# A depthwise convolution on sixteen 32 by 32 squares of TensorE, and token maxima taken over the blocks ahead of one transpose

### Which function is being tuned?

```
def act_quant(x):
    scale = 127.0 / clip(max(abs(x), axis=-1), 1e-05)
    return clip(round(x * scale), -128, 127) / scale
def weight_quant(w):
    scale = 1.0 / clip(mean(abs(w)), 1e-05)
    return clip(round(w * scale), -1, 1) / scale
def bit_linear(x, w):
    return act_quant(x) @ weight_quant(w).T

x = x + attention(layernorm(x))          # 16 heads of 16, scores squared, causal
x = x + gelu(n @ ctx.T) * (n @ ctx.T) @ ctx     # n = layernorm(x)
h = bit_linear(layernorm(x), w1)         # 512 x 1024
h = conv1d over tokens (3 taps, one filter per channel) + conv_b
x = x + bit_linear(silu(h), w2)          # the scale needs max |silu(h)| of each token
```

### What does the change do?

The convolution is cut into 32 by 32 squares. A call takes four blocks; each block has a bank, and its four groups of 32 channels go to four squares that are shifted by the block's number, so that sixteen squares are in use. The rows of `w_down` are loaded in the shifted order, in seven transfers in place of one, and the last step of quantising `w_up` is one instruction in place of three, since `w_up` is no longer swapped. Silu takes four banks in one instruction. For the tiles 0, 1 and 2 VectorE takes the maxima over the eight blocks first (`hidden_peaks`), TensorE transposes the one 128 by 128 result, and VectorE reduces it; tile 3 keeps `hidden_rows`. Waits that an earlier one covers are dropped. The order of the calls is new on every engine.

```diff
-    CALLS = (((0, 1, 2, 3), (4, 5, 6, 7)), ...)
+    SIDE = 4
+    BY_PEAKS = (0, 1, 2)
...
-        diags = sb("diags", [P, NF, 3, Q])
+        diags = sb("diags", [P, NF, 3, ROWS])
...
             def silu(w, c, bank):
...
-                act.activation(act_out[:, fs[0]:fs[-1] + 1:2, a:e], bank_view(bank, w, c, b),
-                               ACT.Silu).then_inc(silu_ready, 1)
+                act.activation(act_out[:, SIDE * c:SIDE * (c + 1), a:e],
+                               psum[:, bank:bank + SIDE, 0:e - a], ACT.Silu).then_inc(silu_ready, 1)
...
+            def hidden_peaks(t):
+                dve.wait_ge(silu_ready, 2 * min(t + 2, T))
+                dve.tensor_reduce(peaks[:, t, :], act_out[:, :, t * P:(t + 1) * P].rearrange("p f t -> p t f"), AX.X,
+                                  ALU.max, apply_absolute_value=True).then_inc(peaks_ready, 1)
+
+            def token_max(t, bank):
+                dve.wait_ge(peaks_in_psum, t + 1)
+                dve.tensor_reduce(mx4[:, t, 1:2], psum[:, bank, 0:P], AX.X, ALU.max).then_inc(token_max_ready, 1)
...
-            def convolve(w, c, banks, *after):
+            def convolve(w, c, bank, *after):
...
+                for b in range(SIDE):
+                    for row in range(0, P, ROWS):
+                        col = (row + b * ROWS) % P
+                        pe.matmul(psum[col:col + ROWS, bank + b, 0:e - a], cb_rows[row:row + ROWS, row:row + ROWS],
+                                  picker[row:row + ROWS, SIDE * c + b, 0:e - a],
+                                  start=True, stop=False, skip_group_check=True)
+                for tap in range(3):
+                    for b in range(SIDE):
+                        for row in range(0, P, ROWS):
+                            col = (row + b * ROWS) % P
+                            ins = pe.matmul(psum[col:col + ROWS, bank + b, 0:e - a],
+                                            diags[row:row + ROWS, SIDE * c + b, tap, :],
+                                            hs[row:row + ROWS, SIDE * c + b, a + tap:e + tap],
+                                            start=False, stop=(tap == 2), skip_group_check=True)
                 ins.then_inc(conv_in_psum, 1)
 
+            def peaks_transpose(t, bank, *after):
+                pe.wait_ge(peaks_ready, t + 1)
+                free(*after)
+                pe.transpose(psum[:, bank, 0:P], peaks[:, t, :], ident[:, :]).then_inc(peaks_in_psum, 1)
...
+            convolve(2, 0, 0)
+            peaks_transpose(0, 7)
+            convolve(2, 1, 0, (silu_ready, 5))
+            xqT_transpose(3, 7)
+            spread_hidden_scales(0, 6)
+            keep_warm(2, 7, ones, (xqT_ready, 4))
+            ffn_up(3, 0, 7)
+            ffn_up(3, 1, 0)
+            peaks_transpose(1, 1)
+            convolve(3, 0, 4, (s2B_ready, 1))
+            keep_warm(2, 0, ones, (hs_ready, 8))
+            spread_hidden_scales(1, 0)
+            convolve(3, 1, 4, (silu_ready, 7))
+            hidden_rows(3, 0, 0, (s2B_ready, 2))
+            ffn_down(0, 0, 1)
+            keep_warm(4, 4, ones, (silu_ready, 8))
+            peaks_transpose(2, 4)
+            hidden_rows(3, 1, 5)
...
```

More of the change, by code:

```diff
@@ L179, in decoder_layer @@
         SUMS = [(t, j) for t in range(T) for j in range(t + 1)]
-        CONVOLVED = [(w, c) for w in range(T) for c in range(len(CALLS[w]))]
-        SILUS = [(w, c, b) for w, c in CONVOLVED for b in range(2)]
+        MAXIMA = [(t, h) for t in range(T) for h in range(2) if h or t not in BY_PEAKS]
+        BY_ROWS = [(t, h) for t, h in MAXIMA if t not in BY_PEAKS]
         UPS = [(t, u) for t in range(T) for u in range(UP_PARTS[t])]
@@ L238, in _ @@
             sp.dma_start(cw[:, :, :], conv_w).then_inc(conv_loaded, 16)
-            sp.dma_start(cw_swapped[0:Q, :, :], conv_w[Q:P]).then_inc(conv_loaded, 16)
-            sp.dma_start(cw_swapped[Q:P, :, :], conv_w[0:Q]).then_inc(conv_loaded, 16)
             sp.dma_start(cb[:, :], conv_b).then_inc(conv_loaded, 16)
-            sp.dma_start(w_raw[:, KD * F:2 * KD * F].rearrange("p (f n) -> p f n", f=NF),
-                         w_down.rearrange("(f p) n -> p f n", p=P)).then_inc(raw_loaded[1], 16)
+            for b in range(SIDE):
+                for a, e in ((0, P - b * ROWS), (P - b * ROWS, P)):
+                    if a < e:
+                        to = (a + b * ROWS) % P
+                        sp.dma_start(w_raw[to:to + e - a, KD * F:2 * KD * F]
+                                     .rearrange("p (f n) -> p f n", f=NF)[:, b::SIDE, :],
+                                     w_down.rearrange("(f p) n -> p f n", p=P)[a:e, b::SIDE, :]).then_inc(raw_loaded[1], 16)
             for t in range(T):
@@ L344, in _ @@
             mask(0, 1)
+            mask(1, 0)
             tap_diagonals(0)
+            mask(1, 1)
             tap_diagonals(1)
+            cast_identity()
+            split_bias()
             tap_diagonals(2)
+            eps_group(2)
             tap_diagonals(3)
[L349 to L354, removed]
             mask(2, 0)
             mask(2, 1)
-            split_bias()
             rstd(1, 0)
             rstd(1, 1)
+            tap_diagonals(4)
             mask(3, 0)
             mask(3, 1)
+            tap_diagonals(5)
             rstd(1, 2)
             rstd(2, 0)
+            tap_diagonals(6)
+            rstd(1, 3)
             rstd(2, 1)
-            rstd(1, 3)
+            tap_diagonals(7)
             rstd(2, 2)
@@ L489, in _ @@
-            v_copy(0, 7)
-            v_copy(1, 6)
+            xn1T_copy(3, 5)
+            k_copy(2, 4)
             square(1, 0, 0)
             square(1, 0, 1)
-            sum_weights(1)
             square(2, 2, 0)
+            v_copy(1, 4)
             square(2, 2, 1)
-            oT_copy(0, 7)
-            oT_copy(1, 5)
+            oT_copy(0, 6)
+            oT_copy(1, 7)
             square(2, 0, 0)
             square(2, 0, 1)
+            k_copy(3, 4)
             onT_copy(0, 7)
-            onT_copy(1, 5)
@@ L516, in _ @@
             square(3, 1, 0)
             square(3, 1, 1)
-            xn2T_copy(1, 6)
+            onT_copy(2, 4)
+            v_copy(3, 5)
+            gelu(0, 1, 6)
+            square(3, 2, 0)
+            xn2T_copy(1, 5)
+            square(3, 2, 1)
+            oT_copy(3, 7)
+            sum_weights(1)
+            bias_rows_copy(4)
+            onT_copy(3, 7)
+            gelu(1, 0, 6)
+            gelu(1, 1, 4)
+            xn2T_copy(2, 7)
             scale_weights(1)
-            square(3, 2, 0)
@@ L555, in _ @@
[L555 to L559, removed]
+            gelu(3, 0, 7)
+            xqT_copy(1, 6)
+            gelu(3, 1, 4)
+            silu(0, 0, 0)
+            silu(0, 1, 0)
+            round_rows(2)
+            silu(1, 0, 0)
+            xqT_copy(2, 7)
+            silu(1, 1, 0)
+            silu(2, 0, 0)
+            round_rows(3)
+            silu(2, 1, 0)
+            xqT_copy(3, 7)
@@ L561, in _ @@
+            s2B_copy(0, 6)
+            silu(3, 0, 4)
+            s2B_copy(1, 0)
+            silu(3, 1, 4)
+            s2B_copy(2, 4)
+            s2B_copy(3, 4)
         @block.vector
@@ L568, in build_head_mask, with build_ident32 @@
                                   AX.XY, ALU.add).then_inc(mask_ready, 1)
+            def build_ident32():
+                dve.wait_ge(consts_ready, 3)
+                dve.tensor_reduce(ident32[:, :], ident[:, :].rearrange("p (b j) -> p j b", b=SIDE),
+                                  AX.X, ALU.add).then_inc(eye32_ready, 1)
             def build_eps():
@@ L645, in floor_up @@
             def floor_up():
-                src = w_part.rearrange("p (k g e h c) -> p k g e h c", k=KD, e=2, h=2, c=Q)
-                dst = w_up_q[:, :, :].rearrange("p k (g e h c) -> p k g e h c", e=2, h=2, c=Q)
                 dve.wait_ge(quantise_up, 2)
[L650 to L656, removed]
+                dve.tensor_scalar(w_up_q[:, :, :].rearrange("p k n -> p (k n)"), w_part, -1.0, None,
+                                  ALU.max).then_inc(quantise_up, 1)
             def floor_down():
@@ L774, in _ @@
             norm(0, 0)
+            build_head_mask()
+            norm(0, 1)
             stats(0, 2)
@@ L792, in _ @@
             divide(0, 7)
-            invert_denominator(1, 5)
-            divide(1, 5)
-            add_attention(0, 5)
+            invert_denominator(1, 6)
+            divide(1, 6)
+            scale_weights(0)
+            cap_weights(0)
+            add_attention(0, 7)
             stats(1, 0)
-            add_attention(1, 4)
             moments(1, 0)
+            norm(1, 0)
+            invert_denominator(2, 7)
+            divide(2, 7)
+            add_attention(1, 6)
             stats(1, 1)
             moments(1, 1)
-            weight_mean(1, 4)
-            norm(1, 0)
             norm(1, 1)
-            invert_denominator(2, 5)
-            divide(2, 5)
             gate(0, 0, 7)
-            gate(0, 1, 4)
+            floor_up()
+            gate(0, 1, 6)
```

(243 more changed lines are left out.)

245 lines of the change are left out of this document (61 added, 184 removed).

### What does the profiler show before the change?

One profiled execution on the slowest core, in us unless ns is written; L12 is line 12 of the kernel. 1 busy time (PEld: TensorE's weight loads), 2 busy tenths in 40 slices (PEclk: granted clock), 3 DMA queues, 4 the chain that ended last, 5 costly groups with the idle time before them and its releaser, 6 DMA issues.

```text
span 99.0 us, 3275 instructions; the slowest of 8 cores (98.1 to 99.0 us)
## 1 busy us (share of the span) xinstructions
PE 92.4 (93%) x1373; PEld 78.7 (79%) x1373; DVE 58.4 (59%) x152; ACT 49.4 (50%) x93; POOL 28.1 (28%) x61
## 2 busy tenths in 40 slices
PE   5967997999999999999999999999999999999970
PEld 5957986869878678797779889889899887899850
DVE  1333738595304073041497478984496959799981
ACT  2323375659987855788974633026956160320100
POOL 6648426089996022700250001220020000000000
PEclk9999999999999999999999999999999999999999
DMA  0899997910000000000000000000000000001102
GB/s 11 219 177 275 355 315 205 306 65 0 7 0 0 0 7 3 0 7 3 0 7 0 0 0 7 0 7 0 0 7 0 7 0 0 7 0 53 60 3 106
DMA packets 4799, 5.49 MB, mean 55 GB/s; under 512 B 688, under 2 KB 4272, under 8 KB 4784
## 3 DMA queue, kind: packets, MB, share of 16 engines
q1 hardware_dynamic: 4240, 4.75, 15.6%
q10 hardware_dynamic: 544, 0.52, 2.5%
HBM read 4.75 MB, written 0.52 MB: 53 GB/s over the span
## 4 chain that ended last, share of the span: by engine, by line
PE 73%; DMA 11%; DVE 8%; issue 3%; SPq 2%
PE psum L924 22%; DMA act_out<-w_up 11%; PE psum L1093 11%; PE psum L973 10%; PE psum L992 10%; PE psum L1037 7%; PE psum L1102 3%; DVE act_out L751 3%; PE psum L929 2%; PE psum L1001 2%; PE psum L1084 2%; PE psum L1117 2%; DVE mx L730 2%; DVE xn L764 1%; SPq L227 1%
## 5 line engine op out<-in xcount | busy, mean ns | idle before, releaser
L395 ACT ACTIVATE A<-psum 128x1024 f32<-128x1024 f32 x20 | 19.4, 1021 | 8.3 <-PE psum L973 8.3
L258 POOL TENSOR_TENSOR rs<-mv,neg_half 128x1 f32<-128x1 f32 x12 | 7.6, 634 | 33.8 <-DVE mv L593 33.7
L973 PE MATMUL psum<-qT,kT 32*128 32x256 f32 x160 | 11.5, 400 | 0.7 <-DVE qT L613 0.7
L1093 PE MATMUL psum<-hs,diags 64*64 64x128 f32 (+2 forms) x384 | 12.0, 269 | 0.0
L935 PE MATMUL psum<-ones 128*128 128x128 f32 x64 | 10.6, 328 | 1.2 <-POOL ones L320 1.2
L935 PEld LDWEIGHTS psum<-ones 128*128 128x128 f32 x64 | 9.9, 240 | 1.2 <-POOL ones L320 1.2
L1093 PEld LDWEIGHTS psum<-hs,diags 64*64 64x64 f32 x384 | 10.5, 133 | 0.0
L992 PE MATMUL psum<-A,V 128*32 128x128 f32 x320 | 10.2, 275 | 0.0
L269 POOL TENSOR_SCALAR_AFFINE_SELECT A<-A 128x1024 f32<-128x1024 f32 x8 | 8.6, 1099 | 5.4 <-ACT A L395 5.4
L992 PEld LDWEIGHTS psum<-A,V 128*32 128x32 f32 x320 | 8.3, 110 | 2.1 <-issue 2.0
L973 PEld LDWEIGHTS psum<-qT,kT 32*128 32x128 f32 x160 | 7.2, 184 | 2.9 <-issue 1.7
(11 more groups left out here) (110 smaller groups left out, 148.4 us busy)
## 6 DMA issues: line engine op xcount, KB each, us to landing
act_out<-w_up SPq DMA_DIRECT2D x1, 1024.0 KB, 11.3
act_out<-w_down SPq DMA_DIRECT2D x1, 1024.0 KB, 10.1
wqk_raw<-w_qk ACTq DMA_DIRECT2D x2, 256.0 KB, 5.7
ctxT<-ctx_cols SPq DMA_DIRECT2D x1, 512.0 KB, 9.9
ctxR<-ctx_rows SPq DMA_DIRECT2D x1, 512.0 KB, 12.2
out<-xn SPq DMA_DIRECT2D x4, 128.0 KB, 1.7
x_in<-x SPq DMA_DIRECT2D x2, 128.0 KB, 4.0
x_in<-x SPq DMA_DIRECT2D x1, 256.0 KB, 7.4
```

Of the source, the lines that this page charges most:

```text
L258: pool.tensor_tensor(rs[n][:, t:t + 1], mv[n][:, t, 1:2], neg_half[:, t:t + 1], ALU.pow).then_inc(rstd_ready[n], 1)
L395: act.activation(A[:, c % RING, 2 * h:2 * h + 2, :, :, :].rearrange("p r m e n -> p (r m e n)"), psum[:, 2 * h:2 * h + 2, :].rearrange("p ...
L973: ins = pe.matmul(psum[:, r, m * 2 * P:(m + 1) * 2 * P], kT[row:row + ROWS, j, m, :], qT[row:row + ROWS, t, m, :, :].rearrange("p e t -> p ...
L1093: ins = pe.matmul(bank_view(bank, w, c, b)[col:col + Q, n, :], diags[row:row + Q, f, tap, :], hs[row:row + Q, f, a + tap:e + tap], start=F ...
```

### How long did it take before?

| what | value |
|---|---|
| median of 3 runs | 103.36 us (101.11 to 103.49) |
| profiled execution, its own time | 100.86 us |
| its span, slowest core | 99.0 us (cores 98.1 to 99.0) |
| TensorE busy | 92.4 us, 93% |
| VectorE busy | 58.4 us, 59% |
| ScalarE busy | 49.4 us, 50% |
| GpSimd busy | 28.1 us, 28% |
| granted TensorE clock | 0.999 to 1.0 of full |

### What happened to the run time?

Run time went up by 7.3%.

The change made the kernel 7% slower: 108.5 us median of four runs against 102.23 us; undisturbed runs lie near 108.4 and 101.1 us, with a ratio of 1.073 (95% interval 1.069 to 1.078). In some executions the cores of one die or of both run at a lower clock and take longer (the first profile of the changed kernel ran at 0.75 of the full clock on all eight); "undisturbed" are the others, and all ratios compare those alone. What follows is from another execution of the changed kernel, core 6, at a clock of 0.997 and a span of 103.1 us.

A forecast was written before the change was run, and what follows sets the result against it. TensorE was taken to bound 63 to 88 us: 3 us of convolution and 2.3 us of transposes saved, 1 to 2 us taken back by VectorE and bank waits, so 101 us becomes 97.5 us, range 94.5 to 102 us.

The forecast's parts named there:

- the price of a pass: Convolution on TensorE: 8 to 10 ns a pass, about 0.9 us a call, eight calls save some 3 us.
- The rival: Convolution: small-square passes start no denser than 27.3 ns, 384 more cost 10.5 us, about 109 us; slower had 0.12.
- The maxima: Maxima: fewer transposes save 2.3 us of TensorE; VectorE wins nothing, about 5.3 us of reductions against 5.
- The start: Ahead of the convolution and maxima: the new orders count as nothing on balance.
- bound the part of the kernel before where the change acts: From 63 to 88 us TensorE sets the time, VectorE close behind at 10.4 of 12.3 us.

### Why was the prediction wrong?

The prediction was 97.5 us, 4% faster; the change was 7% slower, 108.4 against 101.1 us.

**Main cause: TensorE runs out of instructions.** The change does the convolution in 896 pairs of a weight load and a product, bias included, in place of 448. TensorE's instructions arrive in blocks of 16 KB, 128 pairs. While a call runs, a pair goes every 13.8 ns and a block in 1.8 us, but TensorE went on from a stop only 2.2 to 2.9 us after a block's transfer had begun, and no two transfers of these traces began within 3.2 us of each other. So the engine stops, with nothing that the profile shows released: 3.5 us in four stops on a core at the full clock, 1.9 to 5.9 us on the eight cores. With the convolution alone back on 64 by 64 squares, in the changed kernel, the stops were gone and it took 104.4 us. With the kernel before untouched but for its convolution passes, each cut into two of half the tokens, it took 109.5 us with the same stops, 5.7 to 7.0 us a core: twice the convolution's passes, no small square. With the 32 by 32 squares kept and the products in bfloat16, one pass each in place of two, it took 100.55 us, in one run; that rules out a dear small square, but has less work too. So 3.4 to 4 us of the loss come from the number of instructions, and neither from the size of the squares as such nor from the orders. The prediction had no term for their supply, and so put it at nothing.

The Trainium skill, Runtime: NRT & Kernel Launch, section Instruction fetch mechanics, describes the blocks: 16 KiB, 256 instructions, fetched by a queue of the sequencer's own while the last one runs. Its size agrees with the 33 GB/s over 0.5 us of a transfer here. It also says that the fetch is hidden, since the instructions are dispatched more slowly than they are filled in. Here that doesn't hold: 13.8 ns a pair empty a block in 1.8 us, and TensorE went on from a stop 2.2 us after a block's transfer began at the earliest.

**The step that failed first: the price of a pass.** The prediction took 8 to 10 ns a pass, 0.9 us a call and 3 us saved in eight calls. It had read from the bias loads of one call, which start within 0.1 us, that passes can start under 14 ns apart, and chose the lower value without a row for it. The truth was at the bound: an unstopped call takes 1.32 us for 96 passes, 13.8 ns each, where it was 1.31 us for 48. TensorE was busy 13.1 us on the convolution in place of 12.0. Sixteen squares in use won nothing even where the instructions were there. A few loads in a row show how fast the engine can start what it already holds, not how fast it gets more.

**The rival was near in time and not in mechanism.** The prediction's case for a slower kernel said that passes start no denser than 27.3 ns, and 109 us. That is near 108.4 us by luck: passes do start denser, every 13.8 ns, in bursts with stops between. "Slower" had a chance of 0.12. By estimate, blocks 3.4 to 3.7 us apart supply a pair every 27 to 29 ns. Within a call the old convolution took 27.3 ns a pass, so it already used about what such a supply gives, with 0.2 us of stops in all; that there was no room left for twice the instructions could not be read from the pace of a call alone.

**The maxima.** The prediction said that 21 transposes fewer save 2.3 us of TensorE and that VectorE's time for the maxima stays, 5.3 us against 5. The reduction over eight blocks took 1.93 us, not 1.23, and all maxima 8.0 us against 5.2. With the new maxima alone, in the kernel before and its order, it was 4.9% slower: TensorE waited 3.6 us for the three reductions, and its clock fell on three to seven of the eight cores. The new orders hide that: with 64 by 64 squares and the start filled, maxima and orders as in the change, the time was 1.003 of the kernel before. So the 2.3 us were not won either.

**The start was not nothing.** The prediction counted the new orders as neutral. They have 12 filling products (of ones, to keep TensorE busy) ahead of the second tile's transpose, where there were 18. In the profile of the kernel with 64 by 64 squares, three cores wait 2 us there for the first tile and go on at 1.2 GHz for 3.4 us; they span 100.8 to 102.6 us, the others 98.6 to 99.3 us. With six more products ahead of the first transpose, no core fell there, and the time went from 104.4 to a mean of 102.4 us, from 1.028 to 1.003 of the kernel before. That the orders cause this fall isn't shown: one core each of two kernels in the old order, the one with halved passes and the one with the new maxima alone, had it too. How much of the changed kernel's own 108.4 us it makes isn't known either, as one core of eight fell there in its profile.

A fall can follow the stops in the middle too: on core 0 of the changed kernel TensorE stood still from 80.3 to 82.2 us, and the clock was halved from 84 us for 3.4 us. On core 6 a stop of 2.17 us at the same place was followed by no fall. Windows of core 0:

```profile
81.00:82.00 1.00, 0.00 (x0) 0.00 (x0) 1.00 (x1) 0.00 (x0) 0.00 (x0) 1.00 0.00 0
...
84.00:85.00 1.00, 1.00 (x14) 1.00 (x12) 0.33 (x1) 0.00 (x0) 0.00 (x0) 0.51 0.00 0
85.00:86.00 1.00, 1.00 (x42) 0.73 (x43) 0.63 (x3) 0.00 (x0) 0.00 (x0) 0.50 0.00 0
86.00:87.00 1.00, 1.00 (x67) 0.92 (x51) 1.00 (x4) 0.00 (x0) 0.00 (x0) 0.50 0.00 0
```

**What was right.** TensorE did bound the part of the kernel before where the change acts, and VectorE was close behind.

**What stays open.** A stop ends 1.2 to 1.6 us after a block has landed (80.08 and 1.25 us, then 82.77 us); what happens in between isn't in the trace. Nor is what starts a transfer: why the changed kernel's stops of over 1.4 us had only 0 to 39 pairs left when it began, where its shorter ones had 63 to 113, and whether the 3.2 us between two transfers are a limit of their own, is open. Why a float32 pass on a small square takes 13.8 ns and a bfloat16 one 9.6 ns was not tried. How the changed kernel would do with its own start filled was not tried either.

### What carries over to other kernels?

Count TensorE's instructions for each stretch, not only its columns. Here TensorE had the next block of 128 pairs of load and product 2.2 to 2.9 us after the block's transfer began, as the ends of its stops show, and two transfers never began within 3.2 us. Pairs of 13.8 ns ran dry, however well they packed the array; calls of 27.3 ns a pass, with other work between, all but did not (0.2 us of stops). Where between the two the limit lies was not tried; 3.2 us a block are 25 ns a pair, by estimate. A float32 product costs two pairs, so finer tiles in float32 reach the limit at half the number of products that bfloat16 has. When a change takes an engine's idle filler away or makes it wait, look at the granted clock of every core: one with a fall can set the time.

### What did the hardware show that was not expected?

- Blocks of TensorE's instructions, 16 KB each, began 3.2 us apart at the least, in seven kernels; a stop ended 2.2 to 2.9 us after the last one began. The stops were up to 2.3 us long and stand in the profile as "issue".
- A pass of 128 tokens on a 32 by 32 square and one of 64 tokens on a 64 by 64 square have nearly the same pace, 13.8 and 14.6 ns in float32; a bfloat16 pass on a 32 by 32 square takes 9.6 ns.
- VectorE's maximum over eight blocks with a stride of 2 KB (128x1024 to 128x128, out of SBUF) took 1926 ns; 128x512 out of PSUM into one value took 683 ns. Twice the elements took 2.8 times as long; place and form of the result differ too, and which of them costs wasn't tried.
